# Attention on eight cores: keys and queries paired in six groups of half a row of tiles

**Trace summary.** One profiled execution on the slowest core, in us unless ns is written; L12 is line 12 of the kernel. 1 busy time (PEld: TensorE's weight loads), 2 busy tenths in 40 slices (PEclk: granted clock), 3 DMA queues, 4 the chain that ended last, 5 costly groups with the idle time before them and its releaser, 6 DMA issues. The chain is left out here.

```text
span 491.4 us, 14280 instructions; the slowest of 8 cores (482.1 to 491.4 us)
## 1 busy us (share of the span) xinstructions
PE 410.7 (84%) x5593; PEld 278.5 (57%) x5593; DVE 350.8 (71%) x766; ACT 286.1 (58%) x894; POOL 206.9 (42%) x175
## 2 busy tenths in 40 slices
PE   0574997999999999984999698989888398788997
PEld 0253774776777767762333253555555296357885
DVE  2734995999999999986143475879998162873885
ACT  1263995998999989983172577588553112241322
POOL 0005985888898989872005351543400000051000
PEclk9995998999999999998799799999999788897999
DMA  5096784022143311002534856297451220060000
GB/s 136 30 193 150 172 221 112 27 73 71 61 143 119 120 42 34 28 10 50 127 110 102 176 180 160 78 165 154 116 81 35 54 65 3 5 165 1 2 17 32
DMA packets 39415, 44.46 MB, mean 90 GB/s; under 512 B 11632, under 2 KB 34169, under 8 KB 38969
## 3 DMA queue, kind: packets, MB, share of 16 engines
q1 hardware_dynamic: 35788, 36.39, 30.8%
q0 software_dynamic: 2304, 6.43, 4.8%
q10 hardware_dynamic: 1248, 0.64, 0.5%
HBM read 28.87 MB, written 12.51 MB: 84 GB/s over the span
## 5 line engine op out<-in xcount | busy, mean ns | idle before, releaser
L451 ACT ACTIVATE at_probs<-at_sc,at_nmx 128x196 f32<-128x196 f32 x288 | 120.8, 432 | 22.1 <-DVE at_nmx L333 21.7
L302 POOL TENSOR_TENSOR at_probs<-at_probs,at_rs 128x784 f32<-128x784 f32 x72 | 113.7, 1579 | 26.7 <-DVE at_rs L338 26.7
L530 PE MATMUL at_pt<-ident,at_probs 128*98 128x128 f32 x576 | 78.4, 280 | 6.9 <-DVE at_pts L343 4.0
L530 PEld LDWEIGHTS at_pt<-ident,at_probs 128*98 128x98 f32 x576 | 61.1, 130 | 29.0 <-issue 25.6
L333 DVE TENSOR_REDUCE at_nmx<-at_sc 128x4 f32<-128x784 f32 x72 | 69.2, 962 | 3.4 <-PE at_sc L518 3.3
L1027 ACT ACTIVATE dn_mix<-dn_mps 128x432 f32<-128x432 f32 x96 | 46.4, 531 | 42.5 <-PE dn_mps L886 42.3
L517 PE MATMUL at_sc<-at_k_pairs,at_qw 128*128 128x196 f16 x288 | 57.7, 258 | 9.8 <-DVE at_qw L231 7.9
L451 ACT ACTIVATION_READ_ACCUMULATOR at_probs<-at_sc,at_nmx 128x1 f32 x288 | 60.6, 210 | 0.0
L231 POOL TENSOR_TENSOR at_qw<-at_q_pairs,at_hm_wide 128x512 f16<-128x512 f16 x36 | 41.7, 1162 | 40.3 <-DMA at_q_pairs<-attention_queries 39.9
L518 PE MATMUL at_sc<-at_rel_pairs,at_qw 128*128 128x196 f16 x288 | 57.1, 253 | 0.0
L1125 DVE TENSOR_SCALAR dn_mix<-dn_mps 128x432 f32<-128x432 f32 x96 | 53.3, 596 | 3.1 <-PE dn_mps L886 3.0
(11 more groups left out here) (212 smaller groups left out, 616.0 us busy)
## 6 DMA issues: line engine op xcount, KB each, us to landing
fw_memory<-in_spectral SPq DMA_DIRECT2D x8, 512.0 KB, 3.7
at_vs<-attention_values SPq DMA_DIRECT2D x72, 49.0 KB
deform_corners<-dn_split POOLq DMA_DIRECT2D x10, 243.0 KB, 4.0
at_q_pairs<-attention_queries SPq DMA_DIRECT2D x12, 192.0 KB, 7.2
dn_patch<-deform_pixels SPq DMA_DIRECT2D x6, 384.0 KB
dn_offs<-deform_maps POOLq DMA_DIRECT2D x4, 486.0 KB, 7.1
dn_stack<-deform_corners SPq DMA_DIRECT2D x8, 216.0 KB
attention_values<-at_vrow SPq DMA_DIRECT2D x6, 256.0 KB, 8.2
```

Of the source, the lines that this page charges most:

```text
L302: nc.gpsimd.tensor_tensor(probs[s][p][:, :, :, :], probs[s][p][:, :, :, :], rs[s][:, 2 * p:2 * p + 2, :].unsqueeze(3).broadcast_to([P, 2, ...
L451: nc.scalar.activation(probs[s][p][:, b, j, :], sc[p][:, b, NK * j:NK * j + NK], ACT.Exp, bias=nmx[s][:, 2 * p + b, j:j + 1], accum_out=su ...
L530: mm = nc.tensor.transpose(pt[b % 2][0:HK, o:o + P], probs[s][p][:, b % 2, j, HK * c:HK * c + HK], ident)
```

**Timings so far.**

| what | before |
|---|---|
| time, median of 3 runs | 494.52 us (493.69 to 497.04) |
| the profiled execution's own time | 493.33 us |
| its span, slowest core | 491.4 us |
| spans of the 8 cores | 482.1 to 491.4 us |
| busy PE / DVE / ACT / POOL over the span | 84% / 71% / 58% / 42% |
| HBM read, written | 28.87 MB, 12.51 MB |

**Reference program.**

```python
BLOCK, HALO, HEADS = (8, 3, 4); WIN = BLOCK + 2 * HALO        # 14
B, C, H, W = x.shape; d = C // HEADS                          # (4, 32, 96, 96), d = 8
qkv = jnp.einsum('bchw,oc->bohw', x, w_qkv)
q, k, v = jnp.split(qkv, 3, axis=1)
# q: 8x8 tiles, scaled by d ** -0.5;  k, v: the 14x14 window around each tile
k = _unfold_halo(k, nh, nw)
v = _unfold_halo(v, nh, nw)
k = jnp.concatenate([kh + rel_h, kw + rel_w], axis=-1).reshape(-1, WIN * WIN, d)
sim = jnp.einsum('bid,bjd->bij', q, k)
attn = jax.nn.softmax(sim, axis=-1)
out = jnp.einsum('bij,bjd->bid', attn, v)
```

**Patch.** Keys are kept as two images of 54 columns (48 and a halo of 3 on either side) in place of one of 102. Pairing goes by six groups (y, half) of six tiles. Keys are projected in 8 chunks of 7 or 8 rows by 54 columns in place of 6 chunks of 5 rows by 102; queries in 6 chunks of 8 rows by 48 in place of 6 of 4 by 96. The sync queue issues pairs 1 and 2 after the first four value windows, and pairs 3, 4 and 5 and the values of y=1 and y=2 between the windows of later steps. The normalisation of x is written in two halves, the first projections wait for the first half alone, and 16 small matmuls stand on TensorE ahead of them. The halo of x uses the memory of a probability tile.

```diff
-KCHUNK = 5
-QCHUNK = BLK // 2
+XHALVES = 2
+HWIN = NROW // XHALVES
+HQ = HWIN * BLK
+HCOLS = HQ + 2 * HALO
-KEY_CHUNKS = ((0, 1, 2), (3, 4), (5,))
+KEY_ROWS = (((0, 7), (7, WIN)), ((WIN, WIN + BLK),), ((WIN + BLK, PROWS),))
+GROUPS = [(y, h) for y in range(NGY) for h in range(XHALVES)]
+KEYS = [(h, rows) for y, h in GROUPS for rows in KEY_ROWS[y]]
+KEYS_OF = [[i for i, (half, rows) in enumerate(KEYS) if half == h and rows in KEY_ROWS[y]] for y, h in GROUPS]
...
-        k_pairs = sb("k_pairs", [P, Q, PROWS, PCOLS], F16)
+        k_pairs = sb("k_pairs", [P, Q, XHALVES, PROWS, HCOLS], F16)
...
+        def wait_pairs(eng, w):
+            if w % HWIN == 0:
+                g = w // HWIN
+                eng.wait_ge(pairs_in[g % NGY], 32 * PAIRS * (g // NGY + 1))
         def mask(eng, ops, w, p):
-            if w % NROW == 0:
-                eng.wait_ge(pairs_in[w // NROW], 32 * PAIRS)
+            wait_pairs(eng, w)
...
-            def pairs(y):
-                k0, k1 = (PCOLS * KCHUNK * (k_until[y - 1] if y else 0), PCOLS * KCHUNK * k_until[y])
-                q0, q1 = NROW * Q64 * y, NROW * Q64 * (y + 1)
+            def pairs(g):
+                y, half = GROUPS[g]
+                k0, k1 = (HCOLS * (PROWS * half + r) for r in (KEY_ROWS[y][0][0], KEY_ROWS[y][-1][1]))
+                q0, q1 = HWIN * Q64 * g, HWIN * Q64 * (g + 1)
...
-            for y in range(NGY):
-                pairs(y)
-                store_values(y)
-                if y == 0:
-                    for w in range(VSRING):
-                        load_values(w)
+            pairs(0)
+            store_values(0)
+            for w in range(VSRING):
+                load_values(w)
+            pairs(1)
+            pairs(2)
             for w in range(VSRING, NWIN):
                 load_values(w)
+                if w == 5:
+                    pairs(3)
+                    store_values(1)
+                if w == HWIN + VSRING:
+                    pairs(4)
+                    store_values(2)
+                if w == 2 * HWIN + VSRING:
+                    pairs(5)
...
-            nc.vector.tensor_scalar(xp[:, HALO:HALO + QROWS, HALO:HALO + W], x_sb[:, :].rearrange("p (h w) -> p h w", h=QROWS),
-                                    norm.mean, norm.rstd, ALU.subtract, ALU.mult).then_inc(xp_ready, 1)
-            for s in range(2):
+            for s, (r0, r1) in enumerate(((0, QROWS // 2), (QROWS // 2, QROWS))):
+                nc.vector.tensor_scalar(xp[:, HALO + r0:HALO + r1, HALO:HALO + W], x_sb[:, :].rearrange("p (h w) -> p h w", h=QROWS)[:, r0:r1, :],
+                                        norm.mean, norm.rstd, ALU.subtract, ALU.mult).then_inc(xp_ready, 1)
                 r = s * (HALO + QROWS)
...
             norm.gather(pe)
+            keep_busy(nc, ov[1], ident, 16)
             pe.wait_ge(scaled, 1)
             pe.wait_ge(zeros_done, 4)
-            pe.wait_ge(xp_ready, 4)
+            pe.wait_ge(xp_ready, 3)
             for y in range(NGY):
-                for i in KEY_CHUNKS[y]:
-                    project_keys(i)
-                for h in range(2):
-                    project_queries(2 * y + h)
+                for g in range(XHALVES * y, XHALVES * (y + 1)):
+                    for i in KEYS_OF[g]:
+                        project_keys(i)
+                    project_queries(g)
+                if y == 0:
+                    pe.wait_ge(xp_ready, 5)
                 for g in VALUE_GROUPS[y]:
                     project_values(g)
```

More of the change, by code:

```diff
@@ L172, in stage_attention @@
         xp = sb("xp", [P, XROWS, PCOLS])
-        halo = sb("halo", [P, 2, HALO, W])
         edge_rstd = sb("edge_rstd", [P, 2])
-        k_part = [sb(f"k_part{i}", [P, PROWS, PCOLS], F16) for i in range(2)]
+        k_part = [sb(f"k_part{i}", [P, XHALVES, PROWS, HCOLS], F16) for i in range(2)]
         q_part = [sb(f"q_part{i}", [P, NWIN, Q64], F16) for i in range(2)]
-        k_pairs = sb("k_pairs", [P, Q, PROWS, PCOLS], F16)
+        k_pairs = sb("k_pairs", [P, Q, XHALVES, PROWS, HCOLS], F16)
         q_pairs = sb("q_pairs", [P, Q, NWIN, Q64], F16)
@@ L193, in stage_attention @@
         probs = [[sb(f"probs{i}_{p}", [P, 2, 2, NK]) for p in range(2)] for i in range(2)]
+        halo = probs[1][1][:, :, :, :].rearrange("p b j k -> p (b j k)")[:, 0:2 * HALO * W].rearrange("p (s r c) -> p s r c", s=2, r=HALO)
         pts = [[sb(f"pts{i}_{b}", [HK, 2, 2, P]) for b in range(Q)] for i in range(2)]
@@ L210, in stage_attention @@
         normed, pt_ready, even_ready, odd_ready = sem("normed"), sem("pt_ready"), sem("even_ready"), sem("odd_ready")
-        pv_done, wide_ready, masked, res_step = sem("pv_done"), sem("wide_ready"), [sem("masked0"), sem("masked1")], sem("res_step")
+        pv_done, masked, res_step = sem("pv_done"), [sem("masked0"), sem("masked1")], sem("res_step")
         v_loaded = [sem(f"v_loaded{i}") for i in range(VSRING)]
@@ L214, in stage_attention @@
         consts_in = ((relc[:, :], rel), (half[:, :], halves), (hm[:, :], headmask), (inside[:, :], halomask))
-        k_until = [sum(map(len, KEY_CHUNKS[:y + 1])) for y in range(NGY)]
+        k_until = [keys[-1] + 1 for keys in KEYS_OF]
         v_until = [sum(map(len, VALUE_GROUPS[:y + 1])) for y in range(NGY)]
@@ L235, in _ @@
         def _(sp):
-            flat_k = [t[:, :, :].rearrange("p r c -> p (r c)") for t in k_part]
+            flat_k = [t[:, :, :, :].rearrange("p h r c -> p (h r c)") for t in k_part]
             flat_q = [t[:, :, :].rearrange("p x q -> p (x q)") for t in q_part]
-            def pairs(y):
-                k0, k1 = (PCOLS * KCHUNK * (k_until[y - 1] if y else 0), PCOLS * KCHUNK * k_until[y])
-                q0, q1 = NROW * Q64 * y, NROW * Q64 * (y + 1)
+            def pairs(g):
+                y, half = GROUPS[g]
+                k0, k1 = (HCOLS * (PROWS * half + r) for r in (KEY_ROWS[y][0][0], KEY_ROWS[y][-1][1]))
+                q0, q1 = HWIN * Q64 * g, HWIN * Q64 * (g + 1)
@@ L243, in pairs @@
                 for h in range(2):
-                    sp.wait_ge((k_high, k_rest)[h], k_until[y])
+                    sp.wait_ge((k_high, k_rest)[h], k_until[g])
                     sp.dma_start(k_dram[h, :, k0:k1], flat_k[h][:, k0:k1]).then_inc(k_out[h], 16)
                 for h in range(2):
-                    sp.wait_ge((q_high, q_rest)[h], 2 * y + 2)
+                    sp.wait_ge((q_high, q_rest)[h], g + 1)
                     sp.dma_start(q_dram[h, :, q0:q1], flat_q[h][:, q0:q1]).then_inc(q_out[h], 16)
@@ L249, in pairs @@
                 for h in range(2):
-                    sp.wait_ge(k_out[h], 16 * (y + 1))
+                    sp.wait_ge(k_out[h], 16 * (g + 1))
                     for pair in (2 * h, 2 * h + 1):
-                        sp.dma_start(k_pairs[C * pair:C * pair + C, :, :, :].rearrange("p b r c -> p b (r c)")[:, :, k0:k1],
-                                     k_dram[h, :, k0:k1].rearrange("(b c) n -> c b n", b=Q)).then_inc(pairs_in[y], 16)
+                        sp.dma_start(k_pairs[C * pair:C * pair + C, :, :, :, :].rearrange("p b h r c -> p b (h r c)")[:, :, k0:k1],
+                                     k_dram[h, :, k0:k1].rearrange("(b c) n -> c b n", b=Q)).then_inc(pairs_in[g % NGY], 16)
@@ L254, in pairs @@
                 for h in range(2):
-                    sp.wait_ge(q_out[h], 16 * (y + 1))
+                    sp.wait_ge(q_out[h], 16 * (g + 1))
                     for pair in (h, h + 2):
                         sp.dma_start(q_pairs[C * pair:C * pair + C, :, :, :].rearrange("p b x q -> p b (x q)")[:, :, q0:q1],
-                                     q_dram[h, :, q0:q1].rearrange("(b c) n -> c b n", b=Q)).then_inc(pairs_in[y], 16)
+                                     q_dram[h, :, q0:q1].rearrange("(b c) n -> c b n", b=Q)).then_inc(pairs_in[g % NGY], 16)
@@ L307, in _ @@
             nc.gpsimd.memset(xp[:, 0:PROWS, W + HALO:], 0.0).then_inc(zeros_done, 1)
-            pool.wait_ge(wide_ready, 2)
+            pool.wait_ge(rel_ready, 2)
             for w in range(-AHEAD, NWIN):
@@ L320, in rest_keys @@
                 dve.wait_ge(k_high, i + 1)
-                rows = slice(KCHUNK * i, KCHUNK * (i + 1))
-                nc.vector.tensor_tensor(k_part[1][:, rows, :], kps[i % 2][:, 0:KCHUNK * PCOLS].rearrange("p (r c) -> p r c", r=KCHUNK), k_part[0][:, rows, :], ALU.subtract).then_inc(k_rest, 1)
+                half, (r0, r1) = KEYS[i]
+                nc.vector.tensor_tensor(k_part[1][:, half, r0:r1, :], kps[i % 2][:, 0:(r1 - r0) * HCOLS].rearrange("p (r c) -> p r c", c=HCOLS),
+                                        k_part[0][:, half, r0:r1, :], ALU.subtract).then_inc(k_rest, 1)
             def rest_queries(i):
                 dve.wait_ge(q_high, i + 1)
-                y, h = i // 2, i % 2
-                at = lambda t: t[:, NROW * y:NROW * y + NROW, 32 * h:32 * h + 32].rearrange("p x (r c) -> p x r c", r=QCHUNK)
```

(53 more changed lines are left out.)

**After the run.** Faster: a run takes 2.9% less time than it did.

The changed kernel takes 480.65 us (median of 6 runs, 476.44 to 483.37) against 494.75 us for the kernel before (6 runs): 0.971 of it, 95% interval 0.9665 to 0.9754, so 14.1 us less. The profiled execution took 476.44 us, with spans of 470.7 to 474.3 us. The forecast was 482.9 us. Some executions in this document are disturbed and some per cent longer; ratios and intervals here leave them out and medians do not, so the two can differ a little.

A forecast was written before the change was run, and what follows sets the result against it. The prediction took the stage's start to be bounded by the first pairs' trip through DRAM, then by the projections' end. It summed 494.5 - 9 (start) - 3.6 (step 4) + 1 (late groups) = 482.9 us, range 478.5 to 488.0 us.

The forecast's parts named there:

- The trip of the first pairs: Start of the attention: from first key store to first mask, 18.6 us should become about 11 us, pairs landing near 30 us.
- The floor by the projections: Start: first scores also wait for all projections, ending near 32 us, so first mask near 32.5 us; 9 us off the path.
- The earlier start: Before the first key store: two key chunks not three, first half of x alone, warmer TensorE; trip starts some 3 us sooner.
- Step 4, whose value window came late: Value window of step 4, issued near 58 us instead of 73.53 for use near 65 us; TensorE's 3.59 us wait goes.
- The allowance of 1 us for late groups of pairs: Group 1, wanted by step 6's masks near 51.5 us, lands near 51 us; 1 us stall allowed there and in groups 2, 3.
- if the later stages only shift: Condition on the sum of 482.9 us: stages after the changed part move earlier without changing in length.
- The rival (the in-order queue eats the gain): Sync queue: value windows behind five 18.6 us trips; waits some 6 plus 10 us, giving 498 us; no separate chance given.

**Why the prediction was nearly right, and where it was wrong.**

The change brought 14.1 us (494.75 to 480.65 us, ratio 0.971, interval 0.9665 to 0.9754). **The main cause is the attention's start: its first weighing of values comes 8.25 us sooner, 4.35 us of that because the first tiles wait for the round trip of half a row of pairs and not of a whole row, 1.5 us because the projections start sooner and faster. 2 to 3 us more come from the value window of step 4, which is no longer late, and about 4 us from the last stage of the kernel, where a GpSimd product is no longer held up by VectorE.** Positions below are medians over the 8 cores of one profiled execution of each kernel, where no core is named. Those two executions lie 16.9 us apart, so the shares add up to more than the 14.1 us of the medians.

**The trip of the first pairs: right.** The forecast cut the trip of the first pairs through DRAM, from the first key store to the first mask, from 18.6 to 11 us by bytes at the measured 226 GB/s and put the pairs at 30 us. On the slowest core the first key store left at 17.83 us and GpSimd's first mask began at 28.53 us, 10.7 us later; by the median core the trip went from 17.8 to 10.6 us, with the first mask at 29.99 us. With the whole row sent first and the first masks made to wait for it, in the changed kernel, the first weighing of values came 4.35 us later (51.45 against 47.1) and the kernel took 484.4 us.

**The floor by the projections: right on the traced core, smaller by the median.** The forecast said that the first scores wait for the end of all projections, near 32 us, and gain 9 us. On the slowest core they ran at 32.39 us; by the median they went from 41.25 to 33.95 us, 7.3 us, since the projections ended only 1.0 us sooner (33.99 to 33.03 us) and not 2. The first weighing of values gained 8.25 us. The likely reason for the rest is the clock: TensorE stood idle for 7.92 us ahead of the first scores on core 6 before, and from 40 to 60 us it then had a granted clock of 0.72 there (0.72 to 0.87 over the cores), against 0.94 to 1.00 after. No run changed the clock alone, and that term was not in the sum.

**The earlier start: right in direction.** A start 1.3 us sooner, from normalising x in halves, and a warmer TensorE were forecast. The first projection began 0.6 us sooner (17.02 to 16.41 us), and the first key store, forecast some 3 us sooner, left 3.6 us sooner (22.72 to 19.16 us). With both taken out of the changed kernel the first scores came 1.25 us later, the first weighing 1.5 us and the last weighing 1.4 us; the times (480.74 us) can't tell so little. The warming is not sure: the first four key products took 1.52 us on five of the changed kernel's cores and 2.86 us on three, as on all eight of the changed kernel without the 16 small products.

**Step 4, whose value window came late: right in kind, 2 to 3 us, not 3.6.** The forecast took the wait of the slowest core. The cores of the kernel before wait 0 to 3.9 us for that window. From the first to the last weighing went 167.1 us before and 164.15 us after by the median positions, and core by core 164.1 to 169.0 us before (median 166.25) and 164.0 to 164.2 us after. The forecast put the window's issue near 58 us; it was 54.0 us by the median, 51.45 us on the slowest core. The bytes that it gave for the pairs ahead of it (2.2 of the former 3.45 MB) do not fit: by the sizes of the transfers it is 2.9 MB in place of 4.6 MB. Reordering the transfers alone, in the kernel before, gives the same 164.1 us; its time, 0.9955 of before (0.9907 to 1.0002), is not settled by itself.

**The allowance of 1 us for late groups of pairs: not needed.** Nothing in the changed kernel waits for a group after the first; on every core the second group, the tight one, had landed 0.7 to 3.5 us before the first mask of step 6. The same 164.1 us from the first to the last weighing stand whether the groups are whole or half rows.

**The step that failed: "if the later stages only shift".** They did not: from the last weighing to the end went 265.15 us before and 260.6 us after, 4.5 us less in code that the change does not touch. On 7 of the 8 cores before, one GpSimd product of 96x20 elements in the last stage took 5.3 to 6.1 us in place of about 1; on core 6 it ended at 443.26 us, just behind VectorE's unbroken run of 16 products, which ended at 443.03 us. TensorE waited 2.08 us for it and then took 5.49 us in place of 2.94 for its next 24 products. Over the stage its key and query projections took 43.0 us before and 39.25 us after, where no core shows the long product. With these products moved to ScalarE in the kernel before, and its attention left alone, that kernel took 0.993 of its time (0.989 to 0.997), 3.5 us less, and the stretch from the last weighing to the end fell to 261.1 us. So the attention's own share is 11.2 us by the last weighing (222.45 to 211.25 us), against 11.6 us in the forecast, and the forecast time came out 2.3 us too high mainly because of a term from outside the attention. That 11.2 and 11.6 lie so close is in part luck: the start was 0.75 us too high in the sum, step 4 at least 0.6 us, and the 1 us allowed for late groups stood against them.

The Trainium skill, SBUF — State Buffer, section "Who interferes with whom", says that a VectorE instruction with two inputs in SBUF contends with a GpSimd instruction that reads SBUF, and that the port pair the two share is an exclusive lock, with the order of issue deciding who blocks. The trace agrees: VectorE's products read two tiles, both in SBUF, and GpSimd's 5.91 us end 0.23 us behind them. Each VectorE product takes 0.53 us of the run (8.55 / 16), so the wait went on across some ten of them and was not that for one instruction.

**The rival (the in-order queue eats the gain): wrong for this change, and a true danger beside it.** The forecast priced five trips of 18.6 us behind which value windows stand, 498 us. Each of the five later groups held the queue for 5.8 to 8.0 us on core 1 (up to 10.7 us on another core), and spread out they cost nothing. With the same half groups all sent ahead of step 4's window, as the old order had it, every core waited 12.7 to 15.4 us there the attention's last weighing came at 226.5 us, 4 us later than before the change, and the kernel took 494.78 us, 1.004 of before. So the halving pays only together with the spreading.

Why the changed kernel never shows the held product is known in part. The kernel before with its transfers reordered had it on 4 of 8 cores; the changed kernel and the three made from it that keep these products on GpSimd never had it, on 32 cores. In the traces the start of the product tells them apart. In the changed kernel and those three it started 1.68 to 2.51 us behind the start of VectorE's run, as on one core with the reordered transfers (2.38 us), and was never held. On the other 15 cores, all of the kernel before or of the reordered one, it started 2.68 to 3.47 us behind, and was held on 11; on the 4 where it was not, GpSimd's product before it had taken 0.39 to 0.40 us, on the 11 it had taken 0.84 to 0.85 us. On all 11 it ended 0.2 us behind the end of VectorE's run. The product waits for a load, and that load landed later against VectorE's run in these two kernels: 2.79 against 2.35 us on core 6 before and core 1 after. Why it lands later there stays open, and no run moved the load alone.

Of the 8.25 us at the first weighing, 4.35 are shown to be the halving and 1.5 the start. The rest, 2.4 us, was not isolated. The traces point to the first key store, which follows two small key chunks in place of three larger ones: with the start put back as before, the changed kernel still sent it at 20.41 us in place of 22.72.

**What to carry to other kernels.**

Where a pipeline's first step waits for a round trip through memory, cut the first piece to what the first steps need, and then look what the next floor is (here the end of the projections). An in-order queue must at the same time be re-sorted by when each transfer is wanted: smaller pieces in the old order lost all of the gain. And compare the untouched stages too, on all cores: here about 4 of 14 us came from a stage that nobody had edited.

**What the runs showed of the hardware.**

A GpSimd product that takes about 1 us beside a run of VectorE products with two inputs can be held until the run ends: 5.3 to 6.1 us on 7 of 8 cores of the kernel before, and on 4 of 8 with its transfers reordered. It did not happen on any of 33 cores where the product started 1.68 to 2.51 us into the run, and it did on 11 of 15 where it started 2.68 to 3.47 us into it. TensorE's short wait behind it (2.1 us) was followed by a granted clock below 1.00 (0.92 for the 10 us from the first projection, 1.00 on a core where nothing was held), and its next 24 products took 5.49 us in place of 2.94, so that the wait cost about twice its own length.
